# Mamba stage of a vision tower: decay factors in PSUM by chunks of 512 columns, the 64 states written out in line, the next unit's preparation placed between the current unit's states, step sizes finished on GpSimd

**Trace summary.** The page is one execution under the profiler, slowest core; times in us unless marked ns, Lnnn a source line. Parts: engine busy times, 40 slices in busy tenths (PEclk is TensorE's granted clock), DMA queues, the critical chain, the costliest instruction groups (busy, mean ns, idle before and its releaser), DMA issues. The chain is left out here.

```text
span 2693.1 us, 37536 instructions
## 1 busy us (share of the span) xinstructions
PE 2146.5 (80%) x13796; PEld 1340.1 (50%) x13796; DVE 1610.2 (60%) x2657; ACT 860.2 (32%) x1328; POOL 597.0 (22%) x498
## 2 busy tenths in 40 slices
PE   5855746647463899999784999999999999996496
PEld 4721212212121466666753566665666666664385
DVE  3749879598894311111105777777777778775332
ACT  3033242232430311111002545546455455451010
POOL 0005344053442000000001222313323133232101
PEclk9977868878676799999587999999999999998598
DMA  6010000000002277775213011001111011100484
GB/s 166 1 26 0 0 0 0 0 0 0 0 0 74 60 218 220 219 219 167 57 27 73 1 37 37 22 16 36 37 37 36 2 37 37 37 2 1 146 254 142
DMA packets 56946, 164.42 MB, mean 61 GB/s; under 512 B 13430, under 2 KB 30058, under 8 KB 56074
## 3 DMA queue, kind: packets, MB, share of 16 engines
q1 hardware_dynamic: 56042, 160.97, 21.2%
q0 software_dynamic: 768, 1.57, 0.2%
HBM read 153.27 MB, written 9.24 MB: 60 GB/s over the span
## 5 line engine op out<-in xcount | busy, mean ns | idle before, releaser
L629 PE MATMUL mam_y<-s_mam_hc,s_kept_ident 128*128 128x512 f32 x384 | 254.7, 818 | 184.6 <-DVE s_mam_hc L734 184.6
L726 DVE TENSOR_TENSOR_SCAN s_mam_state<-s_mam_da,s_mam_dbu 128x1536 f32<-128x1536 f32 x64 | 326.2, 5101 | 35.8 <-POOL s_mam_dbu L480 30.8
L480 POOL TENSOR_TENSOR s_mam_dbu<-s_mam_dtu,s_mam_b 128x1536 f32<-128x1536 f32 x64 | 243.1, 3805 | 359.0 <-ACT s_mam_b L552 278.3
L1570 PE MATMUL enc_g<-s_enc_h1T,s_enc_w 96*128 96x512 f32 x576 | 260.9, 603 | 15.8 <-ACT s_enc_h1T L1400 15.8
L629 PEld LDWEIGHTS mam_y<-s_mam_hc,s_kept_ident 128*128 128x128 f32 x384 | 93.1, 257 | 320.4 <-DVE s_mam_hc L734 218.8
L1357 POOL TENSOR_TENSOR s_enc_var<-s_enc_var,s_enc_neg_half 128x2 f32<-128x2 f32 x96 | 67.1, 699 | 742.1 <-DVE s_enc_var L1694 742.1
L1580 PE MATMUL enc_g<-s_enc_w,s_enc_gT 128*128 128x192 f32 x1152 | 199.7, 330 | 0.9 <-ACT s_enc_gT L1438 0.9
L1646 DVE TENSOR_SCALAR s_enc_kbd<-s_enc_kT,s_kept_head_rows 96x512 f32<-96x512 f32 x192 | 187.3, 1042 | 18.8 <-ACT s_enc_kT L1408 18.8
L1580 PEld LDWEIGHTS enc_g<-s_enc_w,s_enc_gT 128*128 128x128 f32 x1152 | 185.9, 190 | 5.9 <-issue 1.7
L1506 PE MATMUL enc_g<-s_enc_hT,s_enc_w_qkv 96*96 96x512 f32 x384 | 172.9, 604 | 19.9 <-ACT s_enc_hT L1400 14.1
L1570 PEld LDWEIGHTS enc_g<-s_enc_h1T,s_enc_w 96*128 96x128 f32 x576 | 106.3, 191 | 145.7 <-issue 145.7
(11 more groups left out here) (307 smaller groups left out, 3754.5 us busy)
## 6 DMA issues: line engine op xcount, KB each, us to landing
s_ffn_w<-ffn_w SPq DMA_DIRECT2D x128, 576.0 KB, 3.9
s_enc_w<-enc_w SPq DMA_DIRECT2D x24, 576.0 KB, 8.7
s_moe_wi<-moe_wi SPq DMA_DIRECT2D x23, 576.0 KB, 5.1
s_moe_wo<-moe_wo SPq DMA_DIRECT2D x23, 576.0 KB, 5.2
s_tok_x<-x_grid SPq DMA_DIRECT2D x6, 1296.0 KB, 12.6
s_enc_rows<-enc_rows SPq DMA_DIRECT2D x12, 576.0 KB, 6.8
s_enc_w_qkv<-enc_w_qkv SPq DMA_DIRECT2D x12, 432.0 KB, 3.6
ffn_y_scratch<-s_ffn_y SPq DMA_DIRECT2D x64, 48.0 KB, 3.4
```

The source lines that it names most:

```text
L480: nc.gpsimd.tensor_tensor(dbu[j][:, :, :], dtu[:, :, :], b_sb[j][:, :].unsqueeze(1).broadcast_to([P, CI, HTOK]), ALU.mult).then_inc(dbu_re ...
L629: mm = nc.tensor.matmul(y_bank[c][:, :], kept.ident[:, :], hc[j][:, c, :], start=first, stop=last)
L726: nc.vector.tensor_tensor_scan(state[j][:, :, :].rearrange("p c t -> p (c t)"), da[j][:, :, :].rearrange("p c t -> p (c t)"), dbu[j][:, :, ...
L1570: mm = nc.tensor.matmul(ring.bank(use)[:, :], w_1[f // 2 % 2][:, j, m * P:(m + 1) * P], h1T[:, j, :], start=(j == 0), stop=(j == 1))
```

**Starting point.**

| | us |
|---|---|
| median of 3 runs (2696.11 to 2697.51) | 2696.96 |
| the profiled execution's own time | 2694.92 |
| its span, first to last instruction | 2693.1 |
| Mamba stage in it, from 151.7 to 849.7 | 698.0 |
| of it from the first scan's start to the last scan's end | 603.3 |

**Reference program.**

```
xz = x @ in_w.T;  xc, z = split(xz)
u = silu(conv_b + sum(conv_w[:, k] * xpad[:, k:k+L]))        # causal, 4 taps
dt_low, B, C = split(u @ xproj_w.T)
dt = softplus(dt_low @ dt_w.T + dt_b)
dA = exp(dt * A);  dBu = dt * B * u                           # per channel and state
h = dA_t * h + dBu_t;  y_t = sum over states of h * C_t       # along the tokens
y = (y + u * D) * silu(z);  return y @ out_w.T
```

**Modification.**

- The decay goes to two PSUM banks (`da_bank`) of 512 columns, used in turn by chunk: number q = 3·state + chunk lies in bank q mod 2. The scan is split into three of 128x512, each reading its decay from PSUM and its `dbu` from SBUF. A decay waits until the scan two chunks back has read its bank. The zeros of the first tokens are set once in the banks.
- To free banks, C has one bank instead of two, and B's row passes through the ring bank `mam_g` that the preparation uses too.
- All 64 states are written out in line, without hardware loops. The tables `C_AT` to `SUM_AT` say at which state k of unit n each step of unit n+1's preparation stands on each engine. The tensors that now live in two units at once are doubled (u, dt, dt·u, bc3) or tripled (gate).
- The step sizes end on GpSimd (`step_size`: dt and dt·u), one chunk after the `dbu` of states 13, 14 and 15. VectorE keeps 1+e, the correction and the maximum.
- The silu of u for unit n+1 and the silu of z for unit n stand together after the decays of state 8 (`BURST_AT`), between two table loads on ScalarE.
- A unit's gating follows the first state's scans of the next unit. The output work of half 0 stands in the states of unit 2 (sum) and unit 3 (the rest).

The core of the diff:

```diff
-        u = sb("mam_u", [P, CI, HTOK])
-        gate = [sb(f"mam_gate{d}", [P, CI, HTOK]) for d in range(2)]
+        u = [sb(f"mam_u{i}", [P, CI, HTOK]) for i in range(2)]
+        gate = [sb(f"mam_gate{i}", [P, CI, HTOK]) for i in range(3)]
...
-        da = [sb(f"mam_da{i}", [P, CI, HTOK]) for i in range(2)]
...
-        c_bank = [bank(f"mam_c_ps{i}") for i in range(2)]
+        da_bank = [bank(f"mam_da{i}") for i in range(2)]
+        c_bank = bank("mam_c_ps")
...
+        C_AT, PROJ_AT, DT_AT, Z_AT, BURST_AT = {2: 0, 3: 1, 4: 2}, 9, {10: (0, 1), 11: (2,)}, {12: 0, 13: 1, 14: 2}, 8
+        CONV_AT, BC_AT, SOFT_AT, LOG_AT, SUM_AT = {3: 0, 4: 1, 5: 2}, 10, {12: 0, 13: 1, 14: 2}, {13: 0, 14: 1, 15: 2}, {5: 0, 7: 1}
...
+        def uses(n, k):
+            m, out = n + 1, []
+            if m < N:
+                if k == 0 and m % 2 == 0:
+                    out += [("xT", m, i) for i in range(2)]
+                if k == 1:
+                    out += [("xd", m, i) for i in range(2)]
+                if k in C_AT:
+                    out += [("c", m, C_AT[k])]
+                if k == PROJ_AT:
+                    out += [("proj", m, 0)]
+                if k in DT_AT:
+                    out += [("dt", m, c) for c in DT_AT[k]]
+                if k in Z_AT:
+                    out += [("z", m, Z_AT[k])]
+            if n == 2 and k in SUM_AT:
+                out += [("sum", 0, SUM_AT[k])]
+            if n == 3 and k in (1, 2):
+                out += [("out", 0, 2 * k - 2), ("out", 0, 2 * k - 1)]
+            return out
...
+        for s in range(N * NS):
+            plan += uses(s // NS, s % NS)
+            plan += [("b", 0, s + 2)] if s + 2 < N * NS else []
...
+            def step_size(m, c):
+                i = m % 2
+                pool.wait_ge(log_ready, CI * m + c + 1)
+                pool.wait_ge(max_ready, CI * m + c + 1)
+                nc.gpsimd.tensor_tensor(dt[i][:, c, :], dt1[:, c, :], dte[:, c, :], ALU.add).then_inc(dt_ready, 1)
+                pool.wait_ge(dt_ready, CI * m + c + 1)
+                pool.wait_ge(u_ready, CI * m + c + 1)
+                nc.gpsimd.tensor_tensor(dtu[i][:, c, :], dt[i][:, c, :], u[i][:, c, :], ALU.mult).then_inc(dtu_ready, 1)
+            def drive(s):
+                n = s // NS
+                pool.wait_ge(dtu_ready, CI * (n + 1))
+                pool.wait_ge(b_ready, s + 1)
+                if s >= 2:
+                    pool.wait_ge(scanned, CI * (s - 1))
+                nc.gpsimd.tensor_tensor(dbu[s % 2][:, :, :], dtu[n % 2][:, :, :], b_sb[s % 2][:, :].unsqueeze(1).broadcast_to([P, CI, HTOK]),
+                                        ALU.mult).then_inc(dbu_ready, 1)
...
+            for s in range(N * NS):
+                n, k = s // NS, s % NS
+                drive(s)
+                if n + 1 < N and k in LOG_AT:
+                    step_size(n + 1, LOG_AT[k])
...
+                elif name == "b":
+                    if i >= 2:
+                        act.wait_ge(dbu_ready, i - 1)
+                    ins = nc.scalar.copy(b_sb[i % 2][:, :], src[:, :])
+                    ins.then_inc(b_ready, 1)
+                    act.wait_ge(b_ready, i + 1)
+                    act.sem_inc(ring.free(use), 1)
+                    return
...
+            def decays(s):
+                n, k = s // NS, s % NS
+                for c in range(CI):
+                    q = CI * s + c
+                    if k == 0:
+                        act.wait_ge(dt_ready, CI * n + c + 1)
+                    if q >= 2:
+                        act.wait_ge(scanned, q - 1)
+                    nc.scalar.activation(by_image(da_bank[q % 2][:, :])[:, :, 1:SEQ], by_image(dt[n % 2][:, c, :])[:, :, 1:SEQ], ACT.Exp,
+                                         scale=decay[:, c, k:k + 1]).then_inc(da_ready, 1)
...
+            for s in range(N * NS):
+                n, k = s // NS, s % NS
+                decays(s)
+                if k == BURST_AT:
+                    if n + 1 < N:
+                        silu_u(n + 1)
+                    silu_z(n)
+                    nc.scalar.preload_act_table_set("natural_log_exp_and_others")
+                for use in uses(n, k):
+                    if use[0] == "dt":
+                        softplus_parts(use[1], use[2])
+                    elif use[0] != "out":
+                        evacuate(use)
+                if s + 2 < N * NS:
+                    evacuate(("b", 0, s + 2))
+                if n + 1 < N and k in LOG_AT:
+                    log(n + 1, LOG_AT[k])
...
+            for s in range(N * NS):
+                for use in uses(s // NS, s % NS):
+                    prepare(use)
+                if s + 2 < N * NS:
+                    spread_b(s + 2)
+                spread_c(s)
+                if s:
+                    add(s - 1)
...
+            def softplus(m, c):
+                dve.wait_ge(exp_ready, CI * m + c + 1)
+                step(nc.vector.tensor_scalar(dt1[:, c, :], dte[:, c, :], 1.0, None, ALU.add))
+                nc.vector.scalar_tensor_tensor(dte[:, c, :], dt1[:, c, :], -1.0, dte[:, c, :], ALU.add, ALU.subtract).then_inc(corr_ready, 1)
+                dve.wait_ge(corr_ready, CI * m + c + 1)
+                ring.wait_read(dve, ("dt", m, c))
+                nc.vector.scalar_tensor_tensor(dte[:, c, :], dt[m % 2][:, c, :], 0.0, dte[:, c, :], ALU.max, ALU.subtract).then_inc(max_ready, 1)
...
+            def scan(s, c):
+                q = CI * s + c
+                dve.wait_ge(da_ready, q + 1)
+                if c == 0:
+                    dve.wait_ge(dbu_ready, s + 1)
+                    need(dve, hc_ready, s - 1)
+                nc.vector.tensor_tensor_scan(state[s % 2][:, c, :], da_bank[q % 2][:, :], dbu[s % 2][:, c, :], 0.0, ALU.mult, ALU.add).then_inc(scanned, 1)
+            def times_c(s):
+                dve.wait_ge(scanned, CI * (s + 1))
+                dve.wait_ge(c_full, s + 1)
+                need(dve, y_added, s - 1)
+                nc.vector.tensor_tensor(hc[s % 2][:, :, :], state[s % 2][:, :, :], c_bank[:, :].unsqueeze(1).broadcast_to([P, CI, HTOK]),
+                                        ALU.mult).then_inc(hc_ready, 1)
...
+            def gated_y(n):
+                d = n % 2
+                dve.wait_ge(y_added, NS * (n + 1))
...
+            for s in range(N * NS):
+                n, k = s // NS, s % NS
+                scan(s, 0)
+                if s:
+                    times_c(s - 1)
+                scan(s, 1)
+                scan(s, 2)
+                if k == 0 and n:
+                    gated_y(n - 1)
+                if n + 1 < N:
+                    if k in CONV_AT:
+                        convolve(n + 1, CONV_AT[k])
+                    if k == BC_AT:
+                        thirds(n + 1)
+                    if k in SOFT_AT:
+                        softplus(n + 1, SOFT_AT[k])
```

More of the change, by code:

```diff
@@ L386, in mamba @@
     units = [(hh, d) for hh in range(2) for d in range(2)]
+    N = len(units)
     with ctx:
@@ L465, in _ @@
             nc.gpsimd.memset(xpad[:, :, :, 0:3], 0.0).then_inc(setup, 1)
[L466 to L484, removed]
-                if d == 1:
-                    for k in range(2):
-                        pool.wait_ge(var_ready, 2 * hh + k + 1)
-                        nc.gpsimd.tensor_tensor(var[:, k, :], var[:, k, :], half[:, 0:1].broadcast_to([P, HT]), ALU.pow).then_inc(rstd_ready, 1)
+            pool.wait_ge(setup, 3)
@@ new lines, in _ @@
+            act.wait_ge(setup, 3)
+            for name, count in (("xT", 2), ("xd", 2), ("c", CI)):
+                for i in range(count):
+                    evacuate((name, 0, i))
+            silu_u(0)
+            evacuate(("proj", 0, 0))
+            nc.scalar.preload_act_table_set("natural_log_exp_and_others")
+            for c in range(CI):
+                softplus_parts(0, c)
+            for c in range(CI):
+                log(0, c)
+            for c in range(CI):
+                evacuate(("z", 0, c))
@@ new lines, in total @@
+            def total(hh, i):
+                use = ("sum", hh, i)
+                ring.wait_free(pe, use)
+                pe.wait_ge(gated, 2 * CI * (hh + 1))
+                for e in range(2):
+                    for c in range(CI):
+                        mm = nc.tensor.matmul(ring.bank(use)[0:HD2, :], w_out[:, c, i * HD2:(i + 1) * HD2], gate[(2 * hh + e) % 3][:, c, :],
+                                              start=(e == 0 and c == 0), stop=(e == 1 and c == CI - 1))
+                mm.then_inc(ring.full(use), 1)
@@ L669, in _ @@
+            add(N * NS - 1)
+            for i in range(2):
+                total(1, i)
+            for t in range(HT):
+                out(1, t)
         @block.vector
@@ new lines, in convolve @@
+            def convolve(m, c):
+                ring.wait_read(dve, ("c", m, c))
+                out = by_image(conv[:, c, :])
+                if c == 0 and m:
+                    dve.wait_ge(u_ready, CI * m)
```

(14 more changed lines are left out.)

465 lines of the change are left out of this document (217 added, 248 removed).

**Predicted.** VectorE was taken to bound the loops, chains across engines the boundaries. Terms summed to 541 us between first and last scan against 603.3 (−62), with −3 in the tail: 2632 us, range 2570 to 2700.

**Effect.** Change in run time: -3.9%.

The median of four runs is 2589.73 us (2589.23 to 2594.24), against 2696.53 for the kernel before on the same chip: a ratio of 0.961, with a 95% interval of 0.9593 to 0.9626. That is 107 us less. The forecast was 65 less (2632). The way was right and the time lies in the stated range (2570 to 2700), 42 under the forecast.

A forecast was written before the change was run, and what follows sets the result against it.

The forecast's parts named there:

- The states: 64 states, each three scans of 1.25 us and a product with C: 5.15 a state, 329.6 in all.
- rival of held scans: Scans reading PSUM still wait for GpSimd's `dbu`, 68 to 122 us over 38 states: 2727; chance 0.11.
- convolution's turns: Behind each chunk's first convolution step, `dbu` takes the port for 3.44 us; with the thirds 40.8 over three units.
- rival in which VectorE keeps the port: VectorE's short preparation instructions follow each other without `dbu` taking turns: 2563 us; chance 0.13.
- The thirds: Six thirds on VectorE, 2.9 us a unit, plus one turn of `dbu` of 3.4 in each of three units.
- Step sizes: On GpSimd in states 13 to 15, delaying `dbu` and the next scans: 14.75 us a unit, 44.3 in all.
- Burst, gating, output of half 0: Silu burst at state 8, 13.2 us; gating at state 0, 21; half 0's output in unit 3's states, 24.
- shares of ScalarE and TensorE: Projection copies beyond ScalarE's slack, and adds at 5.14 us making plain states late: 17, bounds 0 and 40.
- rival of a TensorE bound: TensorE stays at the lower clock and bounds plain states at 6.0 to 6.3 us: 2672; chance 0.15.
- The forecast's own case: The whole kernel taking 2600 to 2665 us, around 2632; chance 0.58.
- the convolution's second step: Sign of being right: in states 3 to 5 the second step alone takes about 4 us.
- state 9's wait for a decay: Sign of being right: after state 8's burst, state 9's scan waits for a decay, +4.4 us, three times.

The follow-up runs named there:

- SBUF experiment: The changed kernel with only the decays put back from PSUM into SBUF buffers of 512 columns: 2667.8 us, 0.9912 of the kernel before.
- lump experiment: The changed kernel with each next unit's preparation in one lump at state 14, step sizes behind state 15's `dbu`: 2536.7 us, 0.9425 of the kernel before.
- lump, SBUF: The kernel with preparation in one lump, with its decays also put back into SBUF: 2628.7 us, 0.9757 of the kernel before.
- the gating moved too: Preparation ahead of third scans, step sizes in GpSimd's gaps, plus gating in state 1 ahead of its third scan: 2512.9 us, 0.9333 of the kernel before.

**Why the prediction was right, and short.**

- **The states** (forecast 5.15). The pitch is 5.01 to 5.03, and the first one has no product: 64 of them 320 instead of 330. The scan with a PSUM input had been priced at 1.25 (bounds 1.20 to 1.28) and has a mean of 1.209, no more than from SBUF (last section): that is 8 of the 10. The rival of held scans is refuted by the 1225 maximum, and by the SBUF experiment, which shows what it would have been.
- **The convolution's turns.** Nine chunks at 5.85 above pitch, 52.7 instead of 56.5: right, and shown to be `dbu`'s release by moving it. The rival in which VectorE keeps the port is refuted by the steps of 3797. The thirds were charged a turn in each unit; only one of three had it (6.2 above pitch, against 3.7). In the others B's copy was late on ScalarE, and `dbu`, which waits for it, began only as the thirds ended. 13.5 instead of 18.9. VectorE and GpSimd in the second unit's states, with the turn, and in the first's, without:

```profile
410.78 3.55 POOL L511 TENSOR_TENSOR s_mam_dbu<-s_mam_dtu,s_mam_b 128x1536 f32<-128x1536 f32 x1 [2.60 <-ACT s_mam_b L559]
...
411.08 3.40 DVE L794 COPY s_mam_bc<-s_mam_mid 32x512 bf16<-32x512 bf16 x1
...
278.76 0.28 DVE L794 COPY s_mam_bc<-s_mam_mid 32x512 bf16<-32x512 bf16 x1
...
280.16 3.44 POOL L511 TENSOR_TENSOR s_mam_dbu<-s_mam_dtu,s_mam_b 128x1536 f32<-128x1536 f32 x1 [4.29 <-ACT s_mam_b L559]
```

  The instruction that is held here, 3.40 instead of 0.28, is a copy with one SBUF input. So two SBUF inputs are not the only case that has to wait for GpSimd.
- **Step sizes.** States 12 to 15 cost 55.1 above pitch, softplus included, instead of 61: the queue behind the log is right, the turns within it were charged too high. State 13, whose first scan is at 293.27:

```profile
297.00 1.26 POOL L500 TENSOR_TENSOR s_mam_dt<-s_mam_dt_one,s_mam_dt_exp 128x512 f32<-128x512 f32 x1 [7.42 <-ACT s_mam_dt_one L579]
...
299.78 3.86 POOL L511 TENSOR_TENSOR s_mam_dbu<-s_mam_dtu,s_mam_b 128x1536 f32<-128x1536 f32 x1
...
300.40 3.79 DVE L804 SCALAR_TENSOR_TENSOR s_mam_dt_exp<-s_mam_dt,s_mam_dt_exp 128x512 f32<-128x512 f32 x1
304.12 1.21 DVE L812 TENSOR_TENSOR_SCAN s_mam_state<-mam_da,s_mam_dbu 128x512 f32<-128x512 f32 x1
```

  `dbu` is done 10.4 after the state's start (forecast 9.7), and the next scan starts at 10.85 (forecast 12.55): softplus's last step waits beside `dbu` and not behind it, so the 2.85 of turns added to the end of the queue were not there.
- **Burst, gating, output of half 0**: 12.4, 21.9 and 21.6 instead of 13.2, 21 and 24.
- **The shares of ScalarE and TensorE**: 9.4 instead of 17. No scan and no product waited for an add; the rival of a TensorE bound didn't come, and the granted clock rose from 0.78 to 0.81.

These sum to 507 against 541, from which 34 of the missing 42 come. The others are the first scan, 2.6 earlier where the sum had 0, 1.6 in the tail, 2.3 in later stages, and 1 by which the profiled execution and the medians differ. So no step that carries the sum failed, and no two errors had to cancel: the sum leaned to the dear side in almost every term, by 10 in the states and 8 in the shares most of all.

The number itself is less good than the mechanism. The forecast's own case, 2600 to 2665, was missed, and 2590 lies nearer to the 2563 of the rival in which VectorE keeps the port than to 2632. The range held because it reached down for that rival's sake; the time alone would not have told the two apart, and the convolution's steps did. Of the signs, the scans, the convolution's second step and state 9's wait for a decay (4.06) came as written. Plain states (5.01) lie just under their 5.1, and the stretch of 507 is not about 541. The scans of states 14 and 15 do not wait for `dbu` (the softplus step ahead of them does); the next unit's first one waits, in the second unit for 4.34, until its `dbu` is done.

What the prediction did not ask is whether spreading is worth its place. Its own terms said 541 − 330 = 211 for everything beside the states, against boundaries of some 167 (603 less four loops of 109), and it took the difference without comment; the lump experiment shows that this part of the change, placed as it was, costs some 50.

**What to carry to other kernels.**

When VectorE and GpSimd work side by side, look for VectorE's instructions that read SBUF alone (two inputs here, and one in the case of the copy), and ask which instruction releases GpSimd's next one: an input in PSUM took the scan out of the contest, and a short one can be put ahead of the releasing instruction. Work that is spread into a loop isn't hidden where the loop's bounding engine does it. Here VectorE bounded the states and did most of the preparation; spread, it lost some 50 to one lump as first placed, and won some 12 once its steps had been moved out of `dbu`'s way. So compare the spread version with one lump before keeping it. Put work into another engine's gap one instruction at a time, and look at what is queued behind it.

**What the runs showed of the hardware.**

- A scan of 128x512 has the same duration with its decay in PSUM as in SBUF, where nothing holds it: medians of 1196 (lump, PSUM) and 1195 (lump, SBUF). The Trainium skill's page "VectorE: DVE Perf Modes", section "The TRN2 errata — SBUF-src ops pay a fixed extra latency per instruction", gives a PSUM source 120 cycles of fixed cost against 58 from SBUF at 0.96 GHz, by which (an estimate) it would be 0.065 longer from PSUM; the trace doesn't agree for this instruction.
- GpSimd can be held in its turn: with decays in SBUF its `dbu` takes 4.18 instead of 3.44 in every plain state, because a scan is under way when it starts (at 226.92 beside one from 226.67 to 227.87). Beside a scan with its decay in PSUM it takes 3.45.
- TensorE's mean granted clock from the first to the last scan rose with most of the shorter stretches: 0.77 over 583 us (decays in SBUF, spread), 0.80 over 542 (SBUF, lump), 0.81 over 507 (after the change), 0.88 over 455 (PSUM, lump). It doesn't follow the length alone: with the gating moved too it is 0.87 over 427. What sets it stays open.
